# Keys of the first groups placed one stage earlier, late weights on another queue, and a regrouped normalisation between two stages

### What does this kernel compute?

```python
x = x + _L0_xattn_ref(_layernorm(x, axis=-1), ctx_1024, ctx_1024, ...)      # projects q, k, v
x = x + _L0_ffn_ref(_layernorm(x, axis=-1), ...)                            # low-rank experts
x = x + _L1_xattn_ref(_layernorm(x, axis=-1), ctx_1024, ctx_1024, ...)      # projects, fixed mask
x = x + _L1_ffn_ref(_layernorm(x, axis=-1), ...)                            # mixture of 16 experts
x = x + _L2_xattn_ref(_layernorm(x, axis=-1), ctx_1024, ctx_1024, mask_Bx1xSxS2_ff0, ...)  # no projection of q, k, v
x = x + _L2_ffn_ref(_layernorm(x, axis=-1), ...)                            # channel mix
x = x + _L3_xattn_ref(_layernorm(x, axis=-1), ctx_1024, ctx_1024, mask_SxS2_bk1, ...)      # projects, with biases
x = x + _L3_ffn_ref(_layernorm(x, axis=-1), ...)                            # two layers: local attention, gated MLP

def _layernorm(x, axis=-1, eps=1e-05):
    m = jnp.mean(x, axis=axis, keepdims=True)
    v = jnp.var(x, axis=axis, keepdims=True)
    return (x - m) / jnp.sqrt(v + eps)
```

### Which lines change?

The change has five parts.

1. A new helper KeysAhead loads the context of a coming cross-attention's first group (L0) or first two groups (L1, L2, L3), projects it where the attention projects (L0, L1, L3), copies the result and places it in kblk, all in the block ahead of that attention. That attention skips projection, copy and placement for these groups. In the first block the key weight and the context go ahead of x.
2. The late weights are issued by GpSimd's queue inside the first cross-attention, no longer by SyncE in the first block.
3. In the last cross-attention x is stored to the output group by group, as each group is done.
4. The block that prepared tables is gone; GpSimd makes the tables in the normalisation block. There VectorE normalises 39 tiles in one instruction each, and ScalarE 25 tiles in two passes; GpSimd does none.
5. The first shifted window of the local attention is loaded in the normalisation block, once four tiles are done.

```diff
@@ -215,7 +215,7 @@
         x_chunks = [slice(i * TILES // 4, (i + 1) * TILES // 4) for i in range(4)]
         x_loaded = [signal(f"x_loaded{i}") for i in range(4)]
         loads = [(mask_l3_in[0:S, :], mask_l3), (mask_l3_in[S:P, :], mask_l3)]
...
@@ -243,17 +243,84 @@
             eng.wait_ge(blank.sem, 3)
             eng.memset(kblk[i][:, :, :], 0.0).then_inc(blank.sem, 1)
 
+        class KeysAhead:
+
+            def __init__(self, name, groups=2, project=True):
+                self.name, self.groups, self.projects = name, groups, project
+                self.room = [wide[5], x_norm_t[:, :]][0:groups]
+                self.bank = [ps_pj[:, :], ps_o[:, :]][0:groups]
+                self.read = signal("ctx_ahead_" + name)
+                self.in_psum, self.copied = signal("k_in_psum"), signal("kt_ready")
+                self.placed = signal("k_placed")
+
+            def load(self, sp):
+                for i, room in enumerate(self.room):
+                    sp.dma_start(room, ctx_t[:, i * GTOK:(i + 1) * GTOK]).then_inc(self.read.sem, 16)
+
+            def project(self, pe):
+                if not self.projects:
+                    return
+                pe.wait_ge(self.read.sem, 16 * self.groups)
+                for room, bank in zip(self.room, self.bank):
+                    pe.matmul(bank, attn_w[self.name + "_k"][:, :], room, start=True, stop=True)\
+                      .then_inc(self.in_psum.sem, 1)
+
+            def copy(self, act):
+                if not self.projects:
+                    return
+                bias = col_bias.get(self.name + "_k")
+                for i, (room, bank) in enumerate(zip(self.room, self.bank)):
+                    act.wait_ge(self.in_psum.sem, self.in_psum.base + i + 1)
+                    if bias is None:
+                        act.activation(room, bank, ACT.Copy).then_inc(self.copied.sem, 1)
+                    else:
+                        act.activation(room, bank, ACT.Identity, bias=bias[:, 0:1]).then_inc(self.copied.sem, 1)
+
+            def banks_free(self, pe):
+                if self.projects:
+                    pe.wait_ge(self.copied.sem, self.copied.base + self.groups)
+
+            def place(self, sp):
+                if not self.projects:
+                    sp.wait_ge(self.read.sem, 16 * self.groups)
+                for i, room in enumerate(self.room):
+                    if self.projects:
+                        sp.wait_ge(self.copied.sem, self.copied.base + i + 1)
+                    if i:
+                        sp.wait_ge(self.placed.sem, self.placed.base + 16 * HEADS)
+                    for h in range(HEADS):
+                        rows = slice(h * HD, (h + 1) * HD)
+                        sp.dma_start(kblk[i][rows, h % RH, :], room[rows]).then_inc(self.placed.sem, 16)
+                sp.wait_ge(self.placed.sem, self.placed.base + 16 * HEADS * self.groups)
+
+            def run(self, sp):
+                self.load(sp)
+                self.place(sp)
+
+        key_weight = signal("key_weight")
+        keys_ahead = KeysAhead("L0", 1)
+
         with nc.Block() as block:
             @block.sync
             def _(sp):
+                sp.dma_start(attn_w["L0_k"][:, :], w["L0_k"]).then_inc(key_weight.sem, 16)
+                keys_ahead.load(sp)
                 for part_, s in zip(x_chunks, x_loaded):
                     sp.dma_start(x[:, part_, :], x_in[:, part_, :]).then_inc(s.sem, 16)
                 for dst, src in loads:
                     sp.dma_start(dst, src).then_inc(loaded.sem, 16)
-                sp.wait_ge(zeroed.sem, len(row_bias) + 3)
-                for dst, src in late_loads:
-                    sp.dma_start(dst, src).then_inc(loaded_late.sem, 16)
+                sp.wait_ge(blanked[0].sem, 4)
+                keys_ahead.place(sp)
                 sp.wait_ge(loaded.sem, 16 * len(loads))
+
+            @block.tensor
+            def _(pe):
+                pe.wait_ge(key_weight.sem, 16)
+                keys_ahead.project(pe)
+
+            @block.scalar
+            def _(act):
+                keys_ahead.copy(act)
 
             @block.vector
             def _(dve):
...
@@ -512,7 +581,7 @@
             if not isinstance(value, int) or value > s.base:
                 eng.wait_ge(s.sem, value)
 
-        def cross_attention(name, scale, mask=None, mask_per_seq=None, project=True, relu=False):
+        def cross_attention(name, scale, mask=None, mask_per_seq=None, project=True, relu=False, ahead=2, park=False):
...
@@ -556,6 +625,9 @@
             projected = ps_o[:, 384:384 + P]
             value_weights = wv[:, :].rearrange("p (r j d) -> p r j d", j=2, d=HD)
 
+            def in_advance(g):
+                return isinstance(g, int) and g < ahead
+
             def scores_of(u):
                 return ps_scores[u % 2].rearrange("p c (h k) -> p (c h) k", k=S)
...
@@ -602,18 +674,32 @@
                                 dst = dst.rearrange("p (b k) -> p b k", k=S)
                             sp.dma_start(dst, src[rows]).then_inc(k_placed.sem, 16)
 
+                    def keep_rows(g):
+                        sp.wait_ge(added.sem, added.at(g, GT))
+                        sp.sem_inc(sp_turn.sem, 1)
+                        rows = bass.ds(g * GT, GT)
+                        sp.dma_start(out[:, rows, :], x[:, rows, :]).then_inc(in_out.sem, 16)
+
                     def body(g, par):
                         if has(g + 2):
                             if not project:
                                 wait_past(sp, k_placed, g + 1, 0)
                                 sp.sem_inc(sp_turn.sem, 1)
                             load(g + 2, par)
-                            place_keys(g + 2, par)
+                            if not in_advance(g + 2):
+                                place_keys(g + 2, par)
+                        if park and has(g - 1):
+                            keep_rows(g - 1)
 
                     run_pipeline(sp, body, 2)
+                    if park:
+                        keep_rows(GROUPS - 1)
 
                 @block.gpsimd
                 def _(pool):
+                    if name == "L0":
+                        for dst, src in late_loads:
+                            pool.dma_start(dst, src).then_inc(loaded_late.sem, 16)
                     if bv is None:
                         return
 
@@ -731,7 +817,7 @@
                     act.preload_act_table_set(LN_EXP)
 
                     def keys(g):
-                        if not project:
+                        if not project or in_advance(g):
                             return
                         act.wait_ge(k_in_psum.sem, k_in_psum.at(g, 1))
                         wait_past(act, k_placed, g, 0)
@@ -823,6 +909,8 @@
                 @block.tensor
                 def _(pe):
                     def project_k(g, par):
+                        if in_advance(g):
+                            return
                         wait_past(pe, v_even, g, 0)
                         wait_past(pe, v_odd, g, 0)
                         if project:
...
@@ -1074,7 +1162,13 @@
             gates_t_ready = signal("gates_t_ready", 1)
             y_done = signal("y_done", 1)
 
+            keys_ahead = KeysAhead("L1")
+
             with nc.Block() as block:
+                @block.sync
+                def _(sp):
+                    keys_ahead.run(sp)
+
                 @block.tensor
                 def _(pe):
                     def turn_and_route(g, par, first=False):
@@ -1115,6 +1209,8 @@
                         if ahead2:
                             turn_and_route(g + 2, par)
 
+                    keys_ahead.project(pe)
+                    keys_ahead.banks_free(pe)
                     turn_and_route(0, 0, True)
                     turn_and_route(1, 1)
                     run_groups_2(pe, body)
@@ -1250,7 +1347,13 @@
             bank_s = [ps_pt[:, i, :] for i in range(2)]
             hid = wide[0:SLOTS]
 
+            keys_ahead = KeysAhead("L2", project=False)
+
             with nc.Block() as block:
+                @block.sync
+                def _(sp):
+                    keys_ahead.run(sp)
+
                 @block.tensor
                 def _(pe):
...
@@ -1483,7 +1586,13 @@
             padded = [t[:, :, :, :].rearrange("p b j k -> p (b j k)")[:, 0:GSEQ * (S + 1)]
                       .rearrange("p (b t) -> p b t", t=S + 1) for t in ci]
 
+            keys_ahead = KeysAhead("L3")
+
             with nc.Block() as block:
+                @block.sync
+                def _(sp):
+                    keys_ahead.run(sp)
+
                 @block.tensor
                 def _(pe):
                     def keys(g, par):
@@ -1613,10 +1725,10 @@
                 sp.dma_start(hi[par][b * S + 1:(b + 1) * S, :, half:P],
                              x[b * S:(b + 1) * S - 1, rows, half:P]).then_inc(shift_loaded.sem, 16)
 
-        def move_window(sp):
+        def move_window(sp, there):
 
             def body(g):
```

(133 more changed lines are left out.)

### What did one profiled run look like?

How to read it: one execution, slowest core, us unless ns; L and a number is a source line. 1 busy time by engine, 2 the same in 40 slices (tenths; PEclk the granted TensorE clock), 3 DMA queues, 4 the chain that set the end, 5 groups by cost and what they waited for, 6 DMA issues and landing times. The chain is left out here.

```text
span 3340.7 us, 95362 instructions
## 1 busy us (share of the span) xinstructions
PE 3035.8 (91%) x34128; PEld 2065.1 (62%) x34128; DVE 2487.0 (74%) x5696; ACT 1605.6 (48%) x2545; POOL 968.2 (29%) x1068
## 2 busy tenths in 40 slices
PE   4999677999899998999989994999997989999989
PEld 2666564666566655666656662666675656766655
DVE  5888686887677766777668875888885668888855
ACT  2666214655333324555346652666663346666622
POOL 1000000000000000000100004888883258888834
PEclk9999667999899999999989996999998999999999
DMA  4111001110000002111011111000001100000022
GB/s 144 31 28 26 0 0 25 30 28 20 1 0 0 0 7 45 38 41 23 0 25 31 27 22 60 11 6 9 9 6 23 28 13 7 9 9 9 4 73 78
DMA packets 193283, 79.28 MB, mean 24 GB/s; under 512 B 179154, under 2 KB 182148, under 8 KB 192516
## 3 DMA queue, kind: packets, MB, share of 16 engines
q1 hardware_dynamic: 191876, 73.38, 9.4%
q0 software_dynamic: 1280, 4.20, 0.3%
HBM read 35.71 MB, written 8.39 MB: 13 GB/s over the span
## 5 line engine op out<-in xcount | busy, mean ns | idle before, releaser
L778 ACT ACTIVATE probs_t<-ps_pt 128x1024 f32<-128x1024 f32 x256 | 261.9, 1023 | 385.2 <-PE ps_pt L892 385.2
L640 DVE TENSOR_REDUCE row_max<-ps_s 128x16 f32<-128x1024 f32 x256 | 313.2, 1223 | 133.3 <-PE ps_s L881 130.1
L2000 POOL TENSOR_TENSOR kblk<-kblk 128x1024 f32<-128x1024 f32 x128 | 302.2, 2361 | 133.9 <-DVE kblk L2043 133.9
L624 POOL TENSOR_TENSOR x<-x,out_bias_L 128x512 f32 (+1 forms) x32 | 40.6, 1270 | 1027.3 <-DVE x_norm L426 518.0
L645 DVE TENSOR_TENSOR probs<-ps_s,row_max 128x1024 f32<-128x1024 f32 x256 | 312.0, 1219 | 11.7
L914 PE MATMUL ps_o<-v,probs_t 128*64 128x18 f32 x8192 | 285.1, 212 | 5.4 <-issue 5.2
L914 PEld LDWEIGHTS ps_o<-v,probs_t 128*64 128x64 f32 x8192 | 259.7, 138 | 40.3 <-issue 18.9
L892 PE MATMUL ps_pt<-ident,probs 128*128 128x128 f32 x2048 | 277.2, 278 | 2.2 <-ACT probs L773 2.2
L881 PE MATMUL ps_s<-kblk,q_t 64*64 64x512 f32 x2048 | 272.9, 606 | 6.6 <-issue 6.6
L773 ACT ACTIVATE probs<-probs 128x1024 f32<-128x1024 f32 x256 | 269.6, 1053 | 16.4 <-DVE probs L645 14.8
L1570 POOL TENSOR_TENSOR probs<-probs 128x512 f32<-128x512 f32 x16 | 16.6, 1039 | 866.4 <-ACT probs L1547 866.4
(11 more groups left out here) (306 smaller groups left out, 6801.1 us busy)
## 6 DMA issues: line engine op xcount, KB each, us to landing
ci<-in_ctx_t SPq DMA_DIRECT2D x64, 256.0 KB, 3.0
kblk<-k_t SPq DMA_DIRECT2D x768, 16.0 KB
ci<-x SPq DMA_DIRECT2D x64, 128.0 KB
ci<-x SPq DMA_DIRECT2D x128, 63.0 KB
x<-in_x_in SPq DMA_DIRECT2D x4, 1024.0 KB, 8.2
mask<-in_mask_l SPq DMA_DIRECT2D x64, 64.0 KB, 2.5
kblk<-ci SPq DMA_DIRECT2D x256, 16.0 KB
out<-x SPq DMA_DIRECT2D x1, 4096.0 KB, 11.1
```

The costliest lines, as they stand in the source:

```text
L640: dve.tensor_reduce(row_max[u % 2][:, :], scores_of(u), AX, ALU.max).then_inc(max_ready.sem, 1)
L778: act.activation(probs_t[:, :, :], ps_pt[:, :, :].rearrange("p a (r t) -> p (a r) t", t=P), ACT.Copy).then_inc(pt_ready.sem, 1)
L2000: pool.tensor_tensor(a, a, b_, ALU.add).then_inc(rotated.sem, 1)
```

### How long did it take before?

| | |
|---|---|
| time, median of 3 runs | 3340.41 us (3340.38 to 3340.42) |
| profiled execution, its own time / its span | 3342.4 us / 3340.7 us |
| mean granted TensorE clock (share of 2.4 GHz) | 0.949 |
| TensorE busy | 3035.8 us (91%) |
| VectorE busy | 2487.0 us (74%) |
| ScalarE busy | 1605.6 us (48%) |
| GpSimd busy | 968.2 us (29%) |
| last VectorE instruction of the first block ends | 21.81 us |
| key projection of group 0 starts / first transposes of x start | 39.35 us / 42.12 us |
| one 128x128 pass of ScalarE (o_t<-ps_pt) | 0.27 us |

### What was expected?

No engine is full where the change acts; TensorE waits uncovered, so cuts there come off the span nearly one for one. 19 + 13 + 22.5 = 54.5 us gave 3286 us, range 3270 to 3300.

### Faster or slower?

New time over old: 0.9826, so faster.

The changed kernel takes 3282.62 us (median of 4 runs, 3278.35 to 3286.23) against 3340.39 us for the kernel before: 57.8 us less, a ratio of 0.9826 with a 95% interval of 0.9814 to 0.9838. The forecast was 3286 us. The profiled execution took 3285.16 us, its span is 3283.5 us.

The account below looks back on a forecast made before the run.

Parts of the forecast that it names:

- The start: First block and head of first cross-attention: block ends at about 23 us (minus 10), key projection, copy and wait go; minus 19.
- the strongest way to slower: Late weights on POOL's queue stall the first groups' loads and key placement, added projections keep TensorE's clock low; 3350 us.
- The later cross-attentions: Second to fourth cross-attention: waits of 12.4 and 8.4 us go, two added projections cost 3 to 4 us each; net minus 13.
- The normalisation: Between last cross-attention and first local layer: 17 us in place of 39.6, minus 22.5 us.

### Why the prediction of 3286 us was close, and which of its terms were not

The main cause of the 57.8 us is idle time of TensorE removed at three kinds of stage boundary; its busy time did not change (3035.8 us before, 3036.9 us after). The first block no longer lasts until SyncE has issued the late weights, the later cross-attentions find their first keys placed (with no keys placed ahead 23.9 us of the gain are lost), and ahead of the local attention neither one large store nor two engines that block each other hold up the normalisation. The parts, from the two timelines: the first block ends 11.1 us earlier; the second, third and fourth cross-attention gain 25.9 us together and the stages ahead of them give back 4.7 us; the normalisation between the last cross-attention and the local attention gains 18.1 us, and the local attention behind it 6.7 us.

**The start: forecast 19 us, measured 11.4 us. This step failed.** The prediction added up an earlier end of the first block (10 us), a key projection and its copy (2.8 us) and the wait for placed keys (6.2 us). Up to the first scores that is right: they start 21.3 us earlier. Behind them the lead shrinks to 11.7 us at group 2's first scores. It called the late weights, now issued by GpSimd beside the first groups, something that may eat some, and gave it no number. It did name a stall of the key placement by these weights, as the strongest way to slower, and saw no row that asked for it. They cost 8 to 11 us: with the weights spread over the gaps between placements the first cross-attention takes 302.3 us, with the weights in one go 313.1 us in the changed kernel and 310.4 to 311.7 us in four others whose first stages are alike (there the start gains 12.8 to 14.1 us, still short of 19); the whole gains 69.4 us in place of 57.8. The profile shows how. From 38 to 56 us the DMA engines are 92% to 102% busy at over 300 GB/s, so the keys of group 1, issued by 49.9 us, are used only at 55.5 us; TensorE waits 5.6 us, and then runs at a granted clock of 0.50 (1.2 GHz) until about 64 us. In the kernel before, the same weights moved ahead of the first placement: the DMA engines were full at 30 to 36 us and 11% busy from 42 to 54 us, when group 0's keys were placed. Only group 0's context load met them (issued at 33.43 us, used at 39.35 us). The page "DMA: Bandwidth & Descriptors" of the Trainium skill, section "Issuing engines are not separate DMA queues", says that DMAs started by different engines end up on the same 16 DMA engines and interleave. By that rule moving the weights to GpSimd's queue frees SyncE's issue time and no bandwidth, and the trace agrees: the first block ends 11.1 us earlier, and 8 to 11 us are paid for it behind.

**The later cross-attentions: forecast 13 us net, measured 21.2 us (25.9 less 4.7, of which 0.7 us is the mixture stage). The mechanism was right, two sizes were off.** With no keys placed ahead the gain falls from 57.8 to 33.9 us and the three attentions are back at 320.5, 345.9 and 321.3 us, so the keys are what counts. First, the prediction counted only the waits before the mask matmuls (12.4 us in the second and the fourth together, 8.4 us in the third) and forgot that the second and fourth attention also lose the key projection and its copy from their path, 2.8 us each, though it had that figure for the first one. In both, the first scores came 8.4 to 8.8 us sooner after the start of the stage. Secondly, it charged 3 to 4 us for the projections at the head of the low-rank and channel-mix stages; they cost 1.3 and 2.7 us. In the low-rank stage the first transposes start 3.0 us later, but take 0.66 us in place of 1.11, and the routing matmuls behind them 1.09 in place of 1.95: TensorE had just worked on the projections, and its granted clock was 1.00 from 349 to 352 us, at these transposes and matmuls; ahead of them, and again behind them, it was 0.50, and the second group's routing matmuls took 1.95 us as before. Only the first of the two groups matters. With one group ahead the kernel gains 60.9 us, no less than with two, and group 1 then costs 0.25 us of waiting.

**The normalisation: forecast 22.5 us, measured 22.1 us. Right.** The forecast ran from the end of the last cross-attention to the local attention's first transposes, 39.7 us before and 17.5 us now; 18.1 us of that lie in the block and 4.1 us at the head of the local attention, which gained 6.7 us in all. VectorE was put at 11 us (10.53) and ScalarE at 13.5 us (14.8, the pass that ends last). The parts overlap and don't add up, but each was measured by putting it back alone: the single store lengthens the block by 8.7 us, the old passes by 9.7 us, and the load of the first window starts the local attention's first transposes some 4 us late. What the prediction had not seen is why the old passes took 22.5 us: VectorE and GpSimd did not work in parallel. Beside a VectorE pass of 5.56 us two small GpSimd instructions took 5.71 us in place of 0.58. The page "SBUF — State Buffer" of the Trainium skill, section "Who interferes with whom", says that a VectorE instruction with two SBUF inputs contends with a GpSimd instruction that reads SBUF, and calls the contention for the shared port pair an exclusive lock. By that rule the four passes follow one another, and the trace agrees: with the old passes put back, where GpSimd's two ran after VectorE's, they took 5.56, 5.49, 5.32 and 5.32 us, 21.7 us summed, and in the kernel before 22.3 us passed from the first's start to the last's end. In the changed kernel VectorE's instruction has one SBUF tile and two per-partition scalars, and GpSimd's table instructions keep their 0.58 us beside it.

**The sum.** 54.5 us was forecast and 57.8 us came. The closeness is in part luck: the start gave 7.6 us less than forecast and the later attentions 8.2 us more, and the two misses cancel.

**What stays open.** The local attention gained 6.7 us. With the load of the first window put back at its head it took 497.3 us, as before (497.4), so the window is what counts; 4.1 us of it are the later first transposes. The granted clock over its first 58 us was 0.92 in the changed kernel, 0.86 before and 0.84 with the window put back. The length of TensorE's idle stretch does not explain it: after 28.4 us of idling with the old passes the stage took 488.3 us at 0.91, after 22.9 us with the window put back 497.3 us at 0.84. With the window ahead the stage varied between 488.3 and 494.8 us, so how the other 2.6 us come about isn't settled. The changed kernel's runs spread over 8 us; those of the kernel before spread over 1.5, 2.5 and 6.0 us in the three sets that were taken, and what makes them spread was not tried.

### What carries over to other kernels?

When a load is moved from one queue to another, look for who needs the DMA engines in the stretch where it will run: a queue is issue time, not bandwidth. A set-up step placed one stage ahead is worth every piece of the head's path that it takes out, not the one wait that the profile names, and one group ahead suffices when the pipeline can place the second in time. Before work is split between VectorE and GpSimd, look whether one's instruction grows by just the length of the other's.

### What did the hardware show that was not expected?

- A pair of GpSimd instructions that read SBUF stood still for the whole of a VectorE TENSOR_TENSOR with two SBUF inputs, and the reverse happened too: 0.58 us became 5.71 us, and a 5.5 us VectorE pass became 10.64 us beside a 5.32 us pass of GpSimd.
- With the late weights in flight the last of sixteen 16 KB SBUF-to-SBUF transfers was usable 5.6 us after its issue ended, against 1.5 to 1.6 us without them.
- An idle wait of 5.6 us cost some 3 to 5 us again in clock: the granted clock was 0.50 for the 8 us behind it, and from group 1's first scores to group 2's it took 22.4 us (20.9 to 21.4 us in four kernels with the same wait), against 17.7 us in the kernel before and 17.9 us with the weights spread.
